# A chunked linear recurrence with routing on one core: operands moved to PSUM, tile scores by row sums, GpSimd's work in another order, limits in the last stage

**Profiler page.** How to read it: one execution, slowest core, us unless ns; L and a number is a source line. 1 busy time by engine, 2 the same in 40 slices (tenths; PEclk the granted TensorE clock), 3 DMA queues, 4 the chain that set the end, 5 groups by cost and what they waited for, 6 DMA issues and landing times. The chain is left out here.

```text
span 8359.7 us, 220056 instructions
## 1 busy us (share of the span) xinstructions
PE 7512.8 (90%) x75782; PEld 5505.6 (66%) x75782; DVE 6668.3 (80%) x8330; ACT 4668.4 (56%) x10568; POOL 5670.6 (68%) x3272
## 2 busy tenths in 40 slices
PE   8899999999999999999999997899999989999984
PEld 4577777777777777777777775444444446666653
DVE  7799999999999999999999996222222248888766
ACT  7787878787887788788787784111111112222220
POOL 1599999999999999999999995000000025545534
PEclk9999999999999999999999998999999988888885
DMA  6500000000000000000000001221111122222225
GB/s 213 142 16 0 16 16 0 16 16 0 16 16 5 11 16 16 0 16 16 0 16 16 0 5 68 74 77 70 70 70 70 67 96 78 75 77 76 78 73 163
DMA packets 198621, 390.21 MB, mean 47 GB/s; under 512 B 26273, under 2 KB 52321, under 8 KB 186977
## 3 DMA queue, kind: packets, MB, share of 16 engines
q1 hardware_dynamic: 189520, 370.71, 13.3%
q10 hardware_dynamic: 8976, 17.83, 0.6%
HBM read 208.72 MB, written 179.77 MB: 46 GB/s over the span
## 5 line engine op out<-in xcount | busy, mean ns | idle before, releaser
L494 POOL TENSOR_TENSOR scan_hc<-scan_h,scan_cb 128x1024 f32<-128x1024 f32 x2048 | 4776.0, 2367 | 103.0 <-PE scan_y L617 81.4
L659 DVE TENSOR_TENSOR_SCAN scan_h<-scan_a,scan_carry,scan_u 128x512 f32<-128x512 f32 x4096 | 4800.3, 1255 | 14.9 <-POOL scan_hc L494 7.8
L553 ACT ACTIVATE scan_a<-scan_dt,scan_aneg 128x512 f32<-128x512 f32 x4096 | 2658.4, 708 | 7.4 <-ACT scan_yo L533 7.4
L606 PE MATMUL scan_u<-scan_dg,scan_v 64*128 64x128 f32 x32768 | 2379.8, 285 | 313.3 <-DVE scan_h L659 269.5
L606 PEld LDWEIGHTS scan_u<-scan_dg,scan_v 64*128 64x128 f32 x32768 | 1990.4, 187 | 793.1 <-DVE scan_h L659 556.1
L617 PE MATMUL scan_y<-scan_ident,scan_hc 128*128 128x128 f32 x16408 | 2250.9, 280 | 14.3 <-ACT scan_yo L533 9.9
L617 PEld LDWEIGHTS scan_y<-scan_ident,scan_hc 128*128 128x128 f32 x16408 | 1757.6, 140 | 272.9 <-ACT scan_yo L533 15.7
L524 ACT ACTIVATE scan_dg<-scan_half,scan_bt 128x64 f32<-128x64 f32 x4096 | 1139.0, 341 | 4.8 <-DVE scan_onward L645 4.1
L164 POOL TENSOR_TENSOR mid_r<-mid_ve,mid_half_neg 128x4 f32<-128x4 f32 x32 | 32.4, 1012 | 1406.9 <-DVE mid_ve L132 916.5
L545 ACT ACTIVATE scan_carry<-scan_h,scan_onward 128x4 f32 (+1 forms) x1008 | 303.0, 301 | 933.3 <-DVE scan_h L659 933.2
L1163 POOL TENSOR_TENSOR core_joint<-core_own 128x32 f32<-128x32 f32 x64 | 17.4, 272 | 618.5 <-DVE core_own L1293 561.9
(11 more groups left out here) (206 smaller groups left out, 7248.2 us busy)
## 6 DMA issues: line engine op xcount, KB each, us to landing
scratch_y<-scan_yo ACTq DMA_DIRECT2D x17, 1024.0 KB, 4.3
pre_x<-in_x SPq DMA_DIRECT2D x16, 1024.0 KB, 5.7
scratch_dt<-pre_dt SPq DMA_DIRECT2D x16, 1024.0 KB, 5.9
scratch_vr<-pre_vr SPq DMA_DIRECT2D x16, 1024.0 KB, 4.7
scan_dt<-scratch_dt SPq DMA_DIRECT2D x16, 1024.0 KB, 5.3
scan_v<-scratch_vr SPq DMA_DIRECT2D x32, 512.0 KB, 7.6
mid_yr<-scratch_y SPq DMA_DIRECT2D x16, 1024.0 KB, 7.0
mid_x<-in_x SPq DMA_DIRECT2D x16, 1024.0 KB, 8.3
```

Source lines behind the costliest of these rows:

```text
L494: pool.tensor_tensor(hc[:, q].rearrange("p n (r j) -> p n r j", j=P), h[:, q].rearrange("p n (r j) -> p n r j", j=P), cb[:, bass.ds(b * NS ...
L553: ins = act.activation(a[:, q, n, :], dt[:, par, q, :], ACT.Exp, scale=aneg[:, q, bass.ds(m * 2 + n, 1)])
L606: mm = pe.matmul(u_ps[:, q % 2, g, k * HP:(k + 1) * HP, :], v[row, par, k, q, :], dg[row, buf, k], start=True, stop=True)
L659: ins = dve.tensor_tensor_scan(h[:, q, n, :], a[:, q, n, :], u_ps[:, q % 2, :, :, n].rearrange("p g t -> p (g t)"), carry[:, q, bass.ds(m ...
```

**Old kernel.**

| | before |
|---|---|
| median of three runs | 8359.2 us (8356.88 to 8362.91) |
| profiled execution, its own time | 8361.57 us |
| its span, first to last instruction | 8359.7 us |
| TensorE matmul busy | 7512.8 us (90%) |
| VectorE busy | 6668.3 us (80%) |
| GpSimd busy | 5670.6 us (68%) |
| ScalarE busy | 4668.4 us (56%) |
| mean granted TensorE clock | 0.953 |

**Computes.**

```python
def step(state, inp):
    k_t, v_t, w_t, r_t = inp
    kv = k_t[..., :, None] * v_t[..., None, :]
    state = (1.0 - w_t)[..., :, None] * state + kv
    out = jnp.einsum('bhd,bhde->bhe', r_t, state)
    return (state, out)
...
xn = (x - mu) * jax.lax.rsqrt(var + LN_EPS) * ln_gamma + ln_beta
...
input_sigs = jnp.sign(xf)
cluster_scores = input_sigs @ cluster_sigs.T
best_cluster = jnp.argmax(cluster_scores, axis=-1)
tile_scores = input_sigs @ tile_sigs.T
in_cluster = cluster_assign[None, :] == best_cluster[:, None]
tile_idx = jnp.argmax(jnp.where(in_cluster, tile_scores, -jnp.inf), axis=-1)
...
tile_min = jnp.where(onehot, tok_min[None, :], jnp.inf).min(axis=1)
tile_max = jnp.where(onehot, tok_max[None, :], -jnp.inf).max(axis=1)
```

**Change tried.** In the fourth stage ScalarE copies decays and keys into PSUM, and `decays` reads them there. The tile key no longer comes from TensorE: ScalarE takes the signs, GpSimd multiplies them by the slopes' signs, and VectorE sums each tile's eight, with a ninth column that breaks ties by order. GpSimd's list is reordered: the upper levels of an item run one turn later, with the root between them. `kt`, `o` and `y` share one bank of PSUM; the scores' second half alone takes all eight columns, and the scores are turned by transposes. The limits move to the last stage. In the third stage `skips` comes before `values`.

```diff
-            staggered(dve, NCH, [(1, first_sum), (1, second_sum), (0, keys), (1, more_norms), (0, values), (2, skips)])
+            staggered(dve, NCH, [(1, first_sum), (1, second_sum), (0, keys), (1, more_norms), (2, skips), (0, values)])
...
+        y_ps = ps("y_ps", [P, D]); ak_ps = ps("ak_ps", [P, 2, SUB, C])
+        kt_ps = o_ps = y_ps[:].rearrange("p (q n) -> p q n", q=Q)
+        turned_ps = sc_ps[:].rearrange("p g (t n) -> p (g t) n", n=P)
+        scores_ps = turned_ps[:, :, 0:P:P // H]
...
+                pool_a.inc(pool.tensor_copy(pair_ends(own[:, par]), first[:, par, SUB].rearrange("p (c e) -> p c e", e=2)))
...
+            def more_keys(i, par, m):
+                wider(i, par, 2, 6)
...
+            def last_keys(i, par, m):
+                last = 8
+                for l in range(3, LEVELS):
+                    last = wider(i, par, l, last)
...
+            def flip(i, par, m):
+
+                act_r.wait_all(pool, i)
+                pool_b.inc(pool.tensor_tensor(signs_of, signs_of, by_tile(sgn), ALU.mult))
...
-            pipelined(pool, ITEMS, [(1, root), (3, totals), (4, keys), (1, pick), (4, more_keys)])
+            pipelined(pool, ITEMS, [(3, more_keys), (1, root), (3, last_keys), (3, totals), (1, flip), (4, keys), (1, pick)])
...
-                after.inc(dve.scalar_tensor_tensor(out=ve[:], in0=eps_mul[:], scalar=mv[:, 1:2], in1=eps_add[:], op0=ALU.mult, op1=ALU.add))
+                after.inc(dve.tensor_scalar(ve[:, 0:1], mv[:, 1:2], EPS, None, ALU.add))
+                after.inc(dve.tensor_scalar(ve[:, 1:2], mv[:, 1:2], 1.0 + EPS, EPS * EPS, ALU.mult, ALU.add))
+                after.wait(dve, i, S_VE)
+                after.inc(dve.tensor_scalar(nve[:], ve[:], -0.5, None, ALU.mult))
...
-                after.inc(dve.tensor_scalar(keep[:, 0:1], rt[:, 0:1], 1.0, None, ALU.add))
-                after.inc(dve.tensor_scalar(keep[:, 1:2], rt[:, 0:1], mv[:, 0:1], -1.0, ALU.mult, ALU.mult))
...
-                    decayed = chain.inc(dve.tensor_tensor((rr[:, j - 1] if j else first[:, par])[:, j:W], rr[:, j, j:W], a[:, par, j:j + 1, :].broadcast_to(shape), ALU.mult))
-
-                    chain.inc(dve.tensor_tensor(rk[:, par, j:W, j, :], rr[:, j, j:W], k[:, par, j:j + 1, :].broadcast_to(shape), ALU.mult))
+                    decayed = chain.inc(dve.tensor_tensor((rr[:, j - 1] if j else first[:, par])[:, j:W], rr[:, j, j:W], ak_ps[:, 0, j:j + 1, :].broadcast_to(shape), ALU.mult))
+
+                    chain.inc(dve.tensor_tensor(rk[:, par, j:W, j, :], rr[:, j, j:W], ak_ps[:, 1, j:j + 1, :].broadcast_to(shape), ALU.mult))
...
-                pe_r.wait(dve, i, 2)
-                dve.tensor_tensor(key[:], sc_ps[:, 1, 0:NT], key_row[:], ALU.add).then_inc(key_read, 1)
+                pool_b.wait(dve, i, 2)
+                dve.tensor_reduce(ts[:], sg[:], AX.X, ALU.add).then_inc(key_read, 1)
...
+                after.link(dve, dve.tensor_reduce(cl[:], by_cluster(ts), AX.X, ALU.add))
+                after.link(dve, dve.scalar_tensor_tensor(out=by_cluster(key), in0=cl[:].rearrange("p (c n) -> p c n", n=1).broadcast_to([P, NT // 8, 8]), scalar=256.0, in1=by_cluster(ts), op0=ALU.mult, op1=ALU.add))
...
-                routed.inc(dve.tensor_reduce(mm2[:, 0:1], at(xs), AX.X, ALU.max))
-                routed.link(dve, dve.tensor_reduce(mm2[:, 1:2], at(xs), AX.X, ALU.min, negate=True))
-
-                for e in range(2):
-                    routed.inc(dve.scalar_tensor_tensor(out=ext[:, e, :], in0=pen[:], scalar=mm2[:, e:e + 1], in1=ext[:, e, :], op0=ALU.min, op1=ALU.max))
-                routed.wait(dve, i, routed.n)
-            pipelined(dve, ITEMS, [(1, state), (1, norms), (0, limits), (1, centred), (4, decays), (3, spread_scores), (1, route)])
+                routed.inc(dve.tensor_reduce(at(xs), pr[:].rearrange("p (e n) -> p e n", e=8), AX.X, ALU.add))
+            pipelined(dve, ITEMS, [(1, state), (1, norms), (0, limits), (1, centred), (4, decays), (1, route), (3, spread_scores)])
...
+                for n, src in enumerate((a, k)):
+                    diagonal.inc(act.copy(ak_ps[:, n], src[:, par]))
...
-                    moved.inc(act.copy(scs[:, g * (SUB // 2):(g + 1) * (SUB // 2)], sc_ps[:, g].rearrange("p (t j i) -> p t i j", i=NI, j=SUB)))
+                    seen = (g + 1) * (SUB // 2)
+                    moved.inc(act.copy(scs[:, g * (SUB // 2):(g + 1) * (SUB // 2), :, 0:seen], sc_ps[:, g, 0:SUB // 2 * seen * NI].rearrange("p (t j i) -> p t i j", i=NI, j=seen)))
...
+                act_r.inc(act.activation(keep[:, 0:1], rt[:, 0:1], ACT.Identity, bias=1.0))
+                act_r.link(act, act.activation(keep[:, 1:2], mv[:, 0:1], ACT.Identity, scale=rt[:, 0:1]))
+                act_r.link(act, act.mul(keep[:, 1:2], keep[:, 1:2], -1.0))
...
-                act_r.wait(pe, i - 2, 2)
+                after.wait(pe, i - 1, S_X3)
...
-            def turn_x(i, par, m):
...
-                    mm = pe.matmul(scores_ps[:, t, :], scs[:, t].rearrange("p i j -> p (i j)"), ident[:, 0:P:P // H], start=True, stop=True)
+                    mm = pe.transpose(turned_ps[:, t, :], scs[:, t].rearrange("p i j -> p (i j)"), ident[:])
...
-            def tile_scores(i, par, m):
...
-            pipelined(pe, ITEMS, [(2, tree), (2, turn_keys), (3, products), (1, turn_x), (2, reads), (3, turn_scores), (1, tile_scores), (2, sums), (2, outputs)])
+            pipelined(pe, ITEMS, [(2, tree), (2, turn_keys), (3, products), (2, reads), (3, turn_scores), (2, sums), (2, outputs)])
...
+            pen = hot[:].rearrange("p t e g -> p (t e g)")[:, 0:TILES * NT].rearrange("p (t n) -> p t n", n=NT)
+            dve.tensor_reduce(best[:, 0, :], xs[:], AX.X, ALU.max).then_inc(pre, 1)
+            dve.tensor_reduce(best[:, 1, :], xs[:], AX.X, ALU.min, negate=True).then_inc(pre, 1)
+            count[0] += 2
+            link(dve.tensor_scalar(pen, oh[:], 2.0 * BIG, -BIG, ALU.mult, ALU.add))
+            for e in range(2):
+                link(dve.tensor_tensor(pr[:], pen, best[:, e, :].rearrange("p (t o) -> p t o", o=1).broadcast_to([P, TILES, NT]), ALU.min))
+                n = TILES // 2
+                while n > 1:
+                    link(dve.tensor_tensor(pr[:, 0:n], pr[:, 0:n], pr[:, n:2 * n], ALU.max))
+                    n //= 2
+                dve.tensor_tensor(ext[:, e, :], pr[:, 0], pr[:, 1], ALU.max).then_inc(ext_made, 1)
+                dve.wait_ge(ext_made, e + 1)
```

More of the change, by code:

```diff
@@ L986, in pipelined, with core_phase @@
         turn((items - tail) // 2 + k // 2, k % 2, tail - 1 - k)
-def core_phase(nc, D, H, L, a_s, k_s, r_s, v_s, x2_s, wo_d, gam_d, bet_d, slopes_d, key_row_d, key_pattern_d, mask_d, hmask_d, ident_d, x3_s, oh_out, xs_out, ext_out):
+def core_phase(nc, D, H, L, a_s, k_s, r_s, v_s, x2_s, wo_d, gam_d, bet_d, slopes_d, key_row_d, mask_d, hmask_d, ident_d, x3_s, oh_out, xs_out):
     B = 2
@@ L1025, in core_phase @@
         ot = sb("ot", [P, Q, P]); s = sb("s", [P, 2, Q, P])
-        x3 = sb("x3", [P, D]); xo = sb("xo", [P, 2, D]); xf = sb("xf", [P, D]); sgt = sb("sgt", [P, Q, P]); pr = sb("pr", [P, D])
+        x3 = sb("x3", [P, D]); xo = sb("xo", [P, 2, D]); xf = sb("xf", [P, D]); sg = sb("sg", [P, D // 8, 9]); signs_of = sg[:, :, 0:8]; pr = sb("pr", [P, D])
         wo = sb("wo", [P, Q, D]); gam = sb("gam", [P, D]); bet = sb("bet", [P, D])
         NT = D // 8
-        key_row = sb("key_row", [P, NT]); pattern = sb("pattern", [P, Q, NT]); tiles = sb("tiles", [P, Q, NT])
+        key_row = sb("key_row", [P, NT]); sgn = sb("sgn", [P, D]); diag = sb("diag", [P, Q, P]); ones = sb("ones", [P, P])
         mask = sb("mask", [P, P]); hmask = sb("hmask", [P, P]); ident = sb("ident", [P, P]); heads = sb("heads", [P, 2, P // 8])
[L1031 to L1034, removed]
+        st = sb("st", [P, 6]); mv = sb("mv", [P, 2]); ve = sb("ve", [P, 2]); half_neg = sb("half_neg", [P, 2]); r0 = sb("r0", [P, 2]); rt = sb("rt", [P, 2]); tmp = sb("tmp", [P, 2]); nve = sb("nve", [P, 2])
+        keep = sb("keep", [P, 2])
+        ts = sb("ts", [P, NT]); cl = sb("cl", [P, NT // 8]); key = sb("key", [P, NT]); kmax = sb("kmax", [P, 1]);
+        oh = sb("oh", [P, ITEMS, NT]); xs = sb("xs", [P, ITEMS, 8])
         GRID = slopes_d.shape[0] // D
@@ L1043, in core_phase @@
         final = sem("final")
-        chain = Count(sem("chain"), 1 + 2 * SUB)
-        diagonal = Count(sem("diagonal"), 1)
+        chain = Count(sem("chain"), 2 * SUB)
+        diagonal = Count(sem("diagonal"), 3)
         padded = Count(sem("padded"), 1)
-        pool_a = Count(sem("pool_a"), 6 + 2 * LEVELS)
-        A_TREE, A_KEYS = 4 + 2 * LEVELS, 5 + 2 * LEVELS
+        pool_a = Count(sem("pool_a"), 7 + 2 * LEVELS)
+        A_TREE, A_KEYS = 5 + 2 * LEVELS, 6 + 2 * LEVELS
         totaled = Count(sem("totaled"), 1)
@@ L1065, in core_phase, with by_tile @@
         act_a = Count(sem("act_a"), 4)
[L1067 to L1076, removed]
+        after = Count(sem("after"), 17)
```

(154 more changed lines are left out.)

13 lines of the change are left out of this document (2 added, 11 removed).

**Predicted.** The prediction took a ring of waits (decays, keys, root, norm) to pace the fourth stage, with no engine full. 166 us saved there, about 25 us added in the last stage, nothing for the skip term: minus 141 us; 8215 us, 8120 to 8300.

**Effect.** New time over old: 0.9711, so faster.

The kernel takes 8117.67 us (median of 4 runs, 8112.66 to 8123.72) against 8359.37 us before (median of 4 here): ratio 0.9711, 95% interval 0.9694 to 0.9728. That is 242 us less, where 144 us less were forecast.

What follows compares the result with a forecast made beforehand.

Steps and rivals of the forecast that it cites:

- nothing for the third stage: Third stage: the skip term, now made ahead of the values, was counted as worth nothing.
- 166 us gained in the fourth: Fourth stage: 2.6 us saved on each of 64 items, 166 us in all.
- 25 us lost in the last: Last stage: the limits, five passes over 4096 elements with short steps, add about 25 us.
- a ring: Fourth stage: decays, keys, root and norm wait on one another and set the 19.8 us pace; the change cuts this.
- decays which read PSUM would not wait for GpSimd: Fourth stage, VectorE: decays should not lose time beside GpSimd; if they did, 5 us more an item, 8460 us.
- 19.8 us: Fourth stage before the change: the pace at which each of 64 items was taken to come.
- 17.2 us: Fourth stage after the change: the pace forecast for each item.
- about 1 us together: Fourth stage, VectorE: two big norm instructions and the key, now beside GpSimd, lose about 1 us together.
- 15.9 and 1: Fourth stage, VectorE: its work stays near 15.9 us an item, plus about 1 us lost beside GpSimd.
- 2.6: Fourth stage: the forecast gain per item in us, times 64 giving 166 us.
- 3 us an item: Fourth stage, TensorE: normed rows' turn, tile scores, half a score product and one pass go, leaving near 16 us.

**Why the forecast fell short.**

The forecast, 8215 us with a range from 8120 to 8300 us, had the right direction. The measured 8117.67 us lies 97 us below it and just outside the range. It had three terms: nothing for the third stage, 166 us gained in the fourth, 25 us lost in the last; their sum is 141 us, and the forecast lies 144 us below the kernel before.

**The main cause is the term set to nothing.** "The skip term I count as nothing" is the step that failed. In the third stage VectorE makes a term of skipped rows for TensorE, and the change makes it ahead of the copies of the values. Moving that one piece makes the third stage 117 us shorter, and in the kernel before this line alone gave 116 us (8358.03 to 8241.61), nearly half of the 242 us. With it the forecast would have been 8098 us. The evidence lay in the trace of before: TensorE, 91% busy in that stage (1004.75 of 1100 us), waited 69.1 us in 11 chunks for exactly this term, and then turned its result at a granted clock of 0.50, in 3.67 us instead of 1.91. The forecast gives no reason for the zero. The stage looks full by its share of busy time, which hides a wait of 6.28 us in each chunk, and every later matmul moves back by it.

**The fourth stage was right in mechanism.** It was said that decays, keys, root and norm lie in a ring (each waits for the one before it, and the next item's decays for the norm) and that GpSimd's new order cuts it. With that order alone put back, VectorE waited 3.3 us an item for the root again, and the kernel took 8238.52 us, 121 us more. It was said that decays which read PSUM would not wait for GpSimd. With both operands in SBUF again, an item took 20.41 us instead of 18.25 and the kernel 8258.16 us, 140 us more. The two losses do not add, since the whole stage gained only 144 us: either part without the other is worth little here. In the old order GpSimd ends its last keys before the norm (7610.77 us in the item read) and, but for its flip, stands while VectorE runs the decays from 7613.87 us. In the new order its last product and its flip run beside the decays, and hold them up where both operands are in SBUF. Either way an item takes 20.2 to 20.4 us. That this is near the 20.53 us of before is partly chance: before, items of 19.8 us mix with some of 22 to 23 us, and with either part put back all items take the same time. What ended the long ones was not tried alone.

**Two of its sizes were off, against each other.** The pace before was read from one item, 19.8 us; over 47 items it is 20.53, because in about one of five VectorE waits up to 5.0 us for the output product (41.6 us in 400). The pace after was put at 17.2 us and is 18.25. Here the term for the instructions that now run beside GpSimd failed: "about 1 us together" was 1.9. The two norm instructions went from 742 and 752 ns to 1254 and 1649, and the key, with two SBUF operands, takes 743 ns in the steady stretch and 0.23 us where GpSimd is idle. VectorE is busy 17.5 us of each item (383.03 of 400 us), where 15.9 and 1 were reckoned. The gain per item was 2.28 us, not 2.6, and the stage gave 144 us, not 166. That the two are so near is luck: from the true pace of before, 17.2 us would have promised 3.3 us an item, 213 us.

The Trainium skill bears on these waits, in "SBUF — State Buffer", section "Who interferes with whom": a VectorE instruction with two SBUF inputs contends with a GpSimd instruction that reads SBUF, one with at most one SBUF input, outside what the Trainium skill calls the 2-port perf modes, does not. The trace agrees on both sides: 1356 ns against 275 for the same product with the operand in SBUF or in PSUM.

**TensorE's cuts were counted as 3 us an item and left off the path, which is shown for about half of them.** Putting 1.6 us an item back, by TensorE's busy time, left the pace at 18.25 us. The other half, the removal of the turned rows and the tile scores, was not tried alone, since the order on the other engines depends on it, and it may well have been needed: before, TensorE was busy 369.66 of 400 us, 19.0 us of an item of 20.53, which is more than 18.25. An estimate from the rows: 16.5 us with the first half back (361.27 of 400) and 2.0 us for the other (16.1 us for 24 items and 32.9 us for 25 before) make 18.5 us. Nor were the moves that spare VectorE work tried alone; the limits took it 1.2 us an item before.

**The last stage was right:** 25 us forecast, 23.2 measured, as the five passes over 4096 elements (22 us) and two short reductions ahead of them, for which GpSimd and all that needs the limits wait.

**What to carry to other kernels.**

Read every stage that the diff touches by its longest repeated wait on the fullest engine, not by how full that engine is: here a wait of 6.28 us before each chunk on an engine that is 91% busy, and the slower turn behind it, were worth 117 us, against 144 us for the whole rework of another stage. Where work on GpSimd is moved beside VectorE, price each VectorE instruction with two SBUF operands from a row in which GpSimd works beside it: here a product of 0.28 us took 1.35 us where 1.2 us of GpSimd's product were left, and the norm's two instructions took 0.5 and 0.9 us more. Give the ones that matter an operand in PSUM. Take the pace of a loop from many of its turns. An engine that is off the path after a change may still have been too full for the new pace before it: compare its old busy time per turn with that pace.

**What the runs showed of the hardware that was not expected.**

GpSimd is held up too. Its products of 512 elements took 1283 and 1275 ns before, and 1732 and 1706 ns after (stretch from 7400 to 7900 us), where VectorE's norm runs beside them. First before, then after:

```profile
L1203 POOL TENSOR_TENSOR core_kl<-core_rk,core_far 128x512 f32<-128x512 f32 x24 | 30.8, 1283 | 0.0
```

```profile
L1219 POOL TENSOR_TENSOR core_kl<-core_rk,core_far 128x512 f32<-128x512 f32 x25 | 43.3, 1732 | 0.0
```

With GpSimd's order alone put back they took 1292 and 1288 ns (medians), and the two norm instructions, which then run while GpSimd stands, 752 ns each.

TensorE's clock changed the price of the same work. In the third stage before, the granted clock was 0.50, the lower of the two levels (1.2 GHz), from 6027 to 6030 us, after 6.28 us without work; after, it was 1.00 at the same place. In the fourth stage the output product took 764 ns a matmul before and 605 after: in the item at 7608.5 us of before the first 2.7 us of it ran at a granted clock of 0.50, in the one at 7605.7 us of after all of it at 1.00. But there the low clock moved rather than went: the mean from 7300 to 7700 us is 0.88 in both kernels, and the turn of the keys went from 287 to 389 ns a matmul. Which of the changes in TensorE's list did that was not tried.
